# Dividing 96 hidden channels into column tiles of 64 and 32 in a four-layer image network on one core

**Trace summary.** How to read it: one execution, slowest core, us unless ns; L and a number is a source line. 1 busy time by engine, 2 the same in 40 slices (tenths; PEclk the granted TensorE clock), 3 DMA queues, 4 the chain that set the end, 5 groups by cost and what they waited for, 6 DMA issues and landing times. The chain is left out here.

```text
span 23594.6 us, 427591 instructions
## 1 busy us (share of the span) xinstructions
PE 21749.6 (92%) x136216; PEld 14150.0 (60%) x136216; DVE 15351.8 (65%) x23979; ACT 7709.1 (33%) x22312; POOL 10984.0 (47%) x8568
## 2 busy tenths in 40 slices
PE   6998998989989989899899898998998989899999
PEld 4664446567744465577444655775446557676667
DVE  4445665566679965666799656667996556666643
ACT  3553331145532211455322114553231112222222
POOL 0000000068866620688666206886662058787810
PEclk9999997999999989999999899999998999999999
DMA  3330002545533324455333244553332456666643
GB/s 88 68 70 30 31 31 67 120 106 115 116 84 98 97 83 118 108 115 115 85 97 96 82 118 108 116 115 86 98 97 81 116 122 142 131 139 134 138 86 72
DMA packets 883219, 2311.43 MB, mean 98 GB/s; under 512 B 258404, under 2 KB 510056, under 8 KB 763724
## 3 DMA queue, kind: packets, MB, share of 16 engines
q1 hardware_dynamic: 461904, 1363.08, 25.4%
q0 software_dynamic: 419840, 928.94, 15.8%
HBM read 1913.99 MB, written 385.13 MB: 97 GB/s over the span
## 5 line engine op out<-in xcount | busy, mean ns | idle before, releaser
L1749 POOL DMA_INDIRECT e_got<-table,e_idx x6144 | 7899.5, 1286 | 2836.9 <-issue 1673.8
L1765 POOL DMA_INDIRECT e_got<-table,e_idx x2048 | 2796.3, 1365 | 712.4 <-issue 539.3
L1158 DVE SCALAR_TENSOR_TENSOR b_acc<-b_z,b_dwc,b_acc 112x1024 f32<-112x1024 f32 x2112 | 2611.1, 1275 | 4.2
L285 PE MATMUL d_p<-d_xs,d_ws 125*96 125x512 f32 x9216 | 2477.4, 414 | 82.4 <-issue 59.3
L517 PE MATMUL a_p_qk<-a_wst,a_stack 125*128 125x192 f32 x12288 | 2467.9, 337 | 25.1 <-DMA a_stack<-in_xp 8.6
L1803 DVE TENSOR_TENSOR e_got<-e_got,e_wt 128x1536 f32<-128x1536 f32 x1024 | 1780.5, 1750 | 1053.0 <-DMA e_got<-table,e_idx 1049.7
L517 PEld LDWEIGHTS a_p_qk<-a_wst,a_stack 125*128 125x128 f32 x12288 | 2033.1, 192 | 422.9 <-issue 332.9
L971 PE MATMUL b_p_conv<-b_z,b_diag_a 64*64 64x512 f32 x19008 | 2277.8, 599 | 4.4 <-DVE b_g_a L1172 4.4
L953 PEld LDWEIGHTS b_p_z<-const,b_ym 128*66 128x66 f32 (+2 forms) x12672 | 1514.0, 172 | 1105.0 <-issue 889.5
L285 PEld LDWEIGHTS d_p<-d_xs,d_ws 125*96 125x96 f32 x9216 | 1477.9, 166 | 667.2 <-issue 88.8
L953 PE MATMUL b_p_z<-const,b_ym 128*66 128x128 f32 (+2 forms) x12672 | 1860.4, 286 | 15.3 <-ACT b_z L1070 15.3
(11 more groups left out here) (277 smaller groups left out, 38040.6 us busy)
## 6 DMA issues: line engine op xcount, KB each, us to landing
e_got<-table,e_idx POOLq DMA_INDIRECT x8192
b_x<-planes SPq DMA_DIRECT2D x264, 395.1 KB
a_stack<-in_xp SPq DMA_DIRECT2D x256, 387.0 KB
c_stack<-planes SPq DMA_DIRECT2D x256, 387.0 KB
d_stack<-planes SPq DMA_DIRECT2D x256, 387.0 KB
table<-i_acc SPq DMA_DIRECT2D x256, 384.0 KB, 2.3
b_xr<-planes SPq DMA_DIRECT2D x264, 197.5 KB
planes<-b_out SPq DMA_DIRECT2D x264, 197.5 KB
```

What stands on the lines that cost most here:

```text
L285: mm = pe.matmul(out, ws[i][:, dx, lo:hi], xs[j][:, r0:r0 + QROWS, dx:dx + W], start=(dx == i == j == 0), stop=False)
L1158: dve.scalar_tensor_tensor(out=a, in0=rows, scalar=dwc[0:M[D], D, k:k + 1], in1=a, op0=ALU.mult, op1=ALU.add).then_inc(chain, 1)
L1749: pool.indirect_dma_start(out=self.got[q][:, t, c * REC:(c + 1) * REC], out_offset=None, in_=self.flat, in_offset=bass.IndirectOffsetOnAxi ...
L1765: pool.indirect_dma_start(out=self.got[q][:, t, c * REC:(c + 1) * REC], out_offset=None, in_=self.flat, in_offset=bass.IndirectOffsetOnAxi ...
```

**Old kernel.**

| what | value |
|---|---|
| profiled execution | 23596.13 us (span 23594.6 us) |
| median of 3 runs | 23574.49 us |
| TensorE busy | 21749.6 us (92%) |
| VectorE busy | 15351.8 us (65%) |
| ScalarE busy | 7709.1 us (33%) |
| GpSimd busy | 10984.0 us (47%) |
| first image's front of layer 2 | 4193.6 to 4745 us |
| VectorE's waits there for the second product | 219.9 us |
| layer 3 of three images with gathers | about 19000 to 22570 us |
| layer 3 of the last image | 22580 to 23594 us |
| TensorE busy from 22700 to 23500 us | 798.51 of 800 us, granted clock 1.00 |
| a gather beside layer 3, shortest, mean | 944 ns, 1365 ns; 300 ns idle before one |
| product of VectorE, one a quarter strip (96x512) | 686 ns |

**Task.**

```
# layer 2, front: hidden width 48 + 48 = 96
h1  = gelu(conv3x3(x, w1_off) + b1_off)          # 48 channels
sub = conv1x1(h1, w2_off) + b2_off               # 4 numbers per pixel, make the box
m1  = gelu(conv3x3(x, w1_mod) + b1_mod)          # 48 channels
scale = conv1x1(m1, w2_mod) + b2_mod             # 48 numbers per pixel
...
# layer 3: HID = 96
h = einsum('bchw,oc->bohw', x, w_in)             # 192 channels
h = conv3x3_depthwise(h, w_dw)
x1, x2 = split(h, 2, axis=1)
h = gelu(x1) * x2                                # 96 channels
y = einsum('bchw,oc->bohw', h, w_out)            # 48 channels
y = irfft2(rfft2(8x8 patches of y) * fft_w)
```

**Modification.** The 96 hidden channels are divided into 64 and 32. The 64 of two pieces of the image stand side by side in the 128 columns of the array, and the 32 of four pieces. In the front, a strip's convolution is one round of four tiles of 32 columns, each over a quarter of the pixels, and two rounds of two tiles of 64 columns. The second product adds two matmuls into one bank for two blocks of 128 pixels, with weights that are zero for the other block. In layer 3, a big pass has 64 channels of x1 and the same 64 of x2 in one matmul of 128 columns, over half of the pixels of a half strip; the remaining 32 of x1 and of x2, over both halves, are four tiles of 32 columns in plain float32, straight from the stack. So a half strip has two big passes and one small. The pixels of a half are every second block of 16 columns. The upper and lower parts are made in two pieces a strip in place of four, gelu and product are six instructions a strip in place of four, of 64 partitions each in place of 96. SyncE's load of the next stack waits for the last convolution of the strip in place of the last split. The beats are spread over the new slots, 21.3 a strip as before.

```
# the front: TensorE
+                def sides(tiles, par):
+                    for dx in range(3):
+                        for out, lo, hi, row, side in tiles:
+                            pe.matmul(out, wst[:, dx, lo:hi], stack[par][:, row:row + 4, dx + WIDTH * side:dx + WIDTH * side + WIDTH],
+                                      start=(dx == 0), stop=False)
+                    for out, lo, hi, row, side in tiles:
+                        mm = pe.matmul(out, wrs[0:NREST, lo:hi], rest[par][0:NREST, row:row + 4, WIDTH * side:WIDTH * side + WIDTH],
+                                       start=False, stop=True)
+                    mm.then_inc(conv_ready, 1)
+                def second(n, par, h):
+                    pe.wait_ge(gelu_ready, n * PASSES + 2 + h)
+                    pe.wait_ge(s_copied, (n - 2) * 2 + h + 1)
+                    for y in range(4):
+                        to = p_s[par][h][:, 2 * y * NS:2 * (y + 1) * NS]
+                        pe.matmul(to, big[h][:, 128 * y:128 * y + 128], w2b[:], start=True, stop=False)
+                        mm = pe.matmul(to, small[par][:, 128 * y:128 * y + 128], w2s[:, 2 * h * NS:2 * (h + 1) * NS], start=False, stop=True)
                     mm.then_inc(second_done, 1)
                 def step(u, n, par, load, first):
                     pe.wait_ge(loaded[par], load * STACK_LOAD)
-                    for q in range(NQ):
-                        pe.wait_ge(gelu_ready, n * NQ + q - 1)
-                        conv_full(pe, p_g[q % 2][0:96, :], wst, wrs, stack[par], rest[par], q, 0, 96).then_inc(conv_ready, 1)
-                        if q:
-                            second(n, par, q - 1)
-                        elif not first:
-                            second(n - 1, 1 - par, NQ - 1)
+                    pe.wait_ge(gelu_ready, (n - 2) * PASSES + 1)
+                    sides([(p_m[par][32 * k:32 * k + 32, :], 64, 96, k // 2 * 4, k % 2) for k in range(4)], par)
+                    if not first:
+                        second(n - 1, 1 - par, 1)
+                    for h in range(2):
+                        pe.wait_ge(gelu_ready, (n - 1) * PASSES + 2 + h)
+                        sides([(p_g[h][64 * k:64 * k + 64, :], 0, 64, 4 * h, k) for k in range(2)], par)
+                    second(n, par, 0)
# layer 3: SyncE
-                        sp.wait_ge(lower_done, (first + s + 1) * (2 * NQ))
+                        sp.wait_ge(conv_ready, (first + s + 1) * SLOTS)
# layer 3: TensorE
+                def part(x, side):
+                    return x.rearrange("p y (t s x) -> p s y t x", s=2, x=16)[:, side]
+                def conv_big(out, lo, xs, xe, side, beats):
+                    for dx in range(3):
+                        for k, (i, j) in enumerate(HALVES):
+                            mm = pe.matmul(out, ws[i][:, dx, lo:lo + 128], part(xs[j][:, :, dx:dx + W], side), start=(dx == k == 0), stop=False)
...
+                    for i, j in HALVES:
+                        mm = pe.matmul(out, we[i][0:NREST, lo:lo + 128], part(xe[j][0:NREST, :, :], side), start=False, stop=(i, j) == HALVES[-1])
+                    mm.then_inc(conv_ready, 1)
+                def conv_small(bank, i, h, beats):
+                    tiles = [(bank[SMALL * k:SMALL * k + SMALL, :], HID * (k // 2) + BIG, k % 2) for k in range(4)]
+                    rows = slice(HROWS * h, HROWS * (h + 1))
+                    for dx in range(3):
+                        for out, lo, side in tiles:
+                            mm = pe.matmul(out, wst[:, dx, lo:lo + SMALL], part(stack[i][:, rows, dx:dx + W], side), start=(dx == 0), stop=False)
...
+                    for k, (out, lo, side) in enumerate(tiles):
+                        mm = pe.matmul(out, wrs[0:NREST, lo:lo + SMALL], part(rest[i][0:NREST, rows, 0:W], side), start=False, stop=True)
...
+                    mm.then_inc(conv_ready, 1)
-                        for t in range(HT):
-                            mm = pe.matmul(p_a[:, t * CP:(t + 1) * CP], g[1 - r % 2][:, h * HT + t, :], wo[:], start=True, stop=True)
+                        for t in range(HT // 2):
+                            to = p_a[:, 2 * t * CP:2 * (t + 1) * CP]
+                            pe.matmul(to, gb[1 - r % 2][:, h * (HT // 2) + t, :], wob[:], start=True, stop=False)
+                            mm = pe.matmul(to, gs[1 - r % 2][:, h * (HT // 2) + t, :], wos[:], start=False, stop=True)
+                    def conv(i):
+                        h, p = divmod(i, 3)
+                        bank = p_v[(2 * r + i) % 4]
+                        pe.wait_ge(lower_done, (n * 2 + h + 1) * 2)
+                        pe.wait_ge(g_ready, n * SLOTS + i - 3)
...
+                        if p < 2:
+                            conv_big(bank[:], BIG * p, xs[h], xe[h], p, (1, 3, 5, 7)[:count])
+                        else:
+                            conv_small(bank, r % 2, h, (0, 1, 2, 3)[:count])
# layer 3: ScalarE
+                    act.wait_ge(conv_ready, (w - 1) * 3)
+                    upper(act, xs[h][0][:], stack[k][:, HROWS * h:HROWS * (h + 1), :], upper_done)
...
+                        if front and i == 3 and more:
+                            act.wait_ge(loaded[1 - k], (b * U + v * 3 + (r + 1) // 2 + 1) * STACK_LOAD)
+                            take_upper(1 - k, n * 2 + 2, 0)
+                        if front:
+                            act.wait_ge(conv_ready, n * SLOTS + i + 1)
+                            act.wait_ge(g_ready, n * SLOTS + i - 2)
+                            bank, p = p_v[(2 * r + i) % 4], i % 3
+                            to, x1 = ((g1b[64:128, :], 0), (g1b[0:64, :], 64), (g1s[64:128, :], 0))[p]
+                            act.activation(to, bank[x1:x1 + 64, :], ACT.Gelu).then_inc(gelu_ready, 1)
# layer 3: VectorE
+                    def product(i):
+                        h, p = divmod(i, 3)
+                        dve.wait_ge(gelu_ready, n * SLOTS + i + 1)
+                        dve.wait_ge(a_ready, (n - 1) * 2)
+                        to, f, lo = ((gb, g1b, 64), (gb, g1b, 0), (gs, g1s, 64))[p]
+                        dve.tensor_tensor(to[k][lo:lo + 64].rearrange("p t (y x) -> p y t x", x=16)[:, HROWS * h:HROWS * (h + 1), :, :],
+                                          spread(p_v[(2 * r + i) % 4][lo:lo + 64, :]), spread(f[lo:lo + 64, :]), ALU.mult).then_inc(g_ready, 1)
```

More of the change, by code:

```diff
@@ L1418, in layer2_front @@
         folds, foldr = sb("folds", [CP, 3, NTOP]), sb("foldr", [CP, 3, NREST])
-        w2, b2 = sb("w2", [96, NS]), sb("b2", [128, NS])
+        w2b, w2s, b2 = sb("w2b", [128, 2 * NS]), sb("w2s", [128, 4 * NS]), sb("b2", [128, NS])
         cx, cy = sb("cx", [128, 2]), sb("cy", [128, H])
-        act1 = [sb(f"act1{i}", [96, QPX]) for i in range(2)]
+        big = [sb(f"big{h}", [128, QPX]) for h in range(2)]
+        small = [sb(f"small{i}", [128, QPX]) for i in range(2)]
         sub = sb("sub", [128, N2, NS])
@@ L1443, in layer2_front @@
         NCO = 30
+        PASSES, WIDTH = 3, W // 2
         nu0 = b * U + 2
@@ L1464, in _ @@
             def _(sp):
-                for t, v in ((w1[:], p["w1"]), (w2[:], p["w2"]), (b2[:], p["b2"].broadcast_to([128, NS])),
+                for t, v in ((w1[:], p["w1"]), (w2b[:], p["w2b"]), (w2s[:], p["w2s"]), (b2[:], p["b2"].broadcast_to([128, NS])),
                              (cx[:], p["cx"]), (cy[:], p["cy"].broadcast_to([128, H]))):
@@ L1498, in _ @@
             def _(pe):
-                for sem, k in ((conv_ready, NQ), (second_done, NQ)):
+                for sem, k in ((conv_ready, PASSES), (second_done, 2)):
                     start(pe, sem, k)
-                pe.wait_ge(weights_loaded, 16 * 5 * (b + 1))
+                pe.wait_ge(weights_loaded, 16 * 6 * (b + 1))
                 def begin(n0):
@@ L1526, in step @@
                     pe.wait_ge(loaded[par], load * STACK_LOAD)
-                    for q in range(NQ):
-                        pe.wait_ge(gelu_ready, n * NQ + q - 1)
-                        conv_full(pe, p_g[q % 2][0:96, :], wst, wrs, stack[par], rest[par], q, 0, 96).then_inc(conv_ready, 1)
-                        if q:
-                            second(n, par, q - 1)
-                        elif not first:
-                            second(n - 1, 1 - par, NQ - 1)
+                    pe.wait_ge(gelu_ready, (n - 2) * PASSES + 1)
[6 more added lines that the diff above has]
+                    second(n, par, 0)
                 pipeline(pe, begin, step)
-                second(b * S + 2 + S - 1, 1, NQ - 1)
+                second(b * S + 2 + S - 1, 1, 1)
             @block.scalar
             def _(act):
-                start(act, gelu_ready, NQ)
+                start(act, gelu_ready, PASSES)
                 def step(u, n, par, load, first):
[L1542 to L1546, removed]
+                    act.wait_ge(conv_ready, n * PASSES + 1)
+                    act.wait_ge(second_done, (n - 1) * 2)
```

(157 more changed lines are left out.)

36 lines of the change are left out of this document (18 added, 18 removed).

**Forecast.** The prediction took TensorE to bound the kernel where the change acts. Its terms, 400 (fronts) + 145 (last image) + 240 (other three images), sum to 785 us less, giving 22790 us, range 22620 to 23080.

**Outcome.** Change in run time: -1.0%.

The kernel with the change takes 23322.01 us (median; 23301.56 to 23344.81, 6 runs) against 23573.92 us before in the same comparison: a ratio of 0.9895, 95% interval 0.9882 to 0.9908. That is 252 us less, where 785 were forecast. The profiled execution has a span of 23279.5 us, 315 less than the one before; it was 41 us faster than the median after, and the profiled one before 22 us slower than its median.

A forecast was written before the change was run, and what follows sets the result against it.

The forecast's parts named there:

- 240 from the three joint images: Layer 3 beside the gathers: 430 us possible, 240 taken because of gathers, the earlier stack and two more VectorE products.
- 400 us from the front: Sampling front: three rounds of four steps instead of four, 3.4 us less a strip, 435 us over 128 strips, 400 taken.
- the second product, which was to stay at 3.3 us a strip: Front: the second product keeps its number of weight loads, so its 0.83 us a quarter strip stays.
- The fear that VectorE would set the pace: Front: VectorE, busy some 10 us a strip, must fit into 13.8, in lumps of a pair; 400 taken of 435 us.
- 145 us in the last image: Layer 3, last image: four big passes (11.5 us) and two small rounds (7.0) replace 23.0, 4.5 us less a strip.
- The stack now has to land half a strip sooner: Joint images of layer 3: one of the drags that lower 430 us to 240; no size of its own.
- The gathers hold the joint images up: Joint images: a gather needs at least 1.25 us, 21.3 a strip make 27 us, and their queue often stalls them.
- The prediction's rival, tiles that run in turn: Column tiles sharing 125 rows run in turn, small rounds cost four times as much, near 27400 us; slower had chance 0.04.

**Why the prediction was wrong.**

**The main cause.** The forecast of 785 us was 400 from the fronts, 145 from the last image and 240 from the three joint images, those whose layer 3 shares its time with the gathers. The whole gained 252 us: 331 by the front alone, 78 in the last image, and a loss of 156 in the joint images, which rose from 3546 to 3702 us. The change makes the split parts in halves of a strip, and puts the split of the next strip's first half into the fourth of six slots on ScalarE and VectorE, where it was in the seventh of eight. In the strip looked at, the stack's load was issued 7 us after the last strip's store and landed 17 us after its issue. ScalarE reached the split 9.5 us too soon, VectorE stood behind it, then the residual, then TensorE's inverse transform for 7.9 us. With the load taken out and all else left, these images took 3313 us, 389 less; in the kernel before the same cut was worth 24 us. With the load kept and the split moved to the last slot they took 3440 us, and the whole kernel 23077 us, against 23322 with the change as it is. With both edits it was 3419 us: in the last slot the load costs 20 us.

**"400 us from the front": the mechanism was right, the sum too high.** Tiles of 64 and of 32 columns over the same 125 rows run side by side: a round of four tiles took 3.58 us and one of two 3.50, where one tile of 96 columns took 3.48. The Trainium skill, "TensorEngine Tiling (Array Packing)", section "Overview", gives up to 2x for 64 columns and up to 4x for 32; this case's trace agrees: four tiles took 3.58 us together, and one tile of 96 columns with as many records of its own 3.48. A strip fell from 17.24 to 14.55 us, so 2.7 and not 3.4 a strip: the second product, which was to stay at 3.3 us a strip, takes about 3.9, and a round is up to 0.1 us longer. Over 128 strips that is some 345 us. With the front alone changed the kernel took 23252 us against 23583 in the same comparison, 331 less, and the stretch that holds the fronts shrank by 311 to 393 us in six profiled executions of that code. The fear that VectorE would set the pace did not come true: TensorE was busy for the whole of the window from 4190 to 4630 us (440.00 of 440.00 us), VectorE for 305.

**"145 us in the last image": half of it.** It fell by 78 us, from 1014 to 936, with TensorE busy for 696.86 of 700 us, so the path was named rightly and a term was mis-sized. A big pass was put at 2.87 us, as a pass of 96 columns, and takes 3.19. With contiguous halves in place of every second block of 16 pixels it takes 2.91, and the last image 901 us. So 35 of the missing 67 us are the strided read. The small rounds at 3.63 for 3.48 make another 10, the 0.04 us left of a big pass 5, and the product with w_out, 1.70 to 1.81 for 1.70 us, up to 7; some 10 us stay open.
**"The stack now has to land half a strip sooner": this is the step that failed; the right thing was named and not priced.** The prediction took it as one of several drags that together leave 240 of 430 us; it cost 389. By the slots it is a quarter of a strip sooner (from 6/8 to 3/6 of the strip), some 9 us. It could have been followed in the timeline before: SyncE issues the load after the store of the last strip, in both kernels. In one strip before, the load was issued at 20033.9 us and the split wanted it 27 us later, at 20060.6; in the strip told of under the main cause it was wanted 8 us after the issue and landed after 17. In two strips of three the stack's load also stood behind the boxes' store and load in SyncE's program, and was issued some 7 us after the strip's own store; no run moved it ahead of them. So the wait came in nearly every strip: 87 of 93 splits within the images stood, 7.5 us each, against 7 before.

**"The gathers hold the joint images up": not so.** With no stack to wait for the joint images take 3313 us, 233 less than before or 2.4 us a strip, just as much as the last image gained, which has no gathers (78 us in 32 strips). VectorE's waits for the gathers' data in these images were 423 us then, against 660 before, and a gather took 1.25 us in the mean, not 1.37. That 3313 is near the 3306 that the forecast amounts to is luck: the 430 us it started from were too high by the mis-sized passes, and the discount for drags came to the same.

**The clock.** It fell with the gaps: 0.95 to 0.90 granted over the joint images, and 0.94 with no load. So the wait costs more than its length. Before, TensorE was busy for 3190 and idle for 356 of 3546 us; after, for 3027 and 675 of 3702; with the load taken out, for 2942 and 371 of 3313. Of the 389 us that the load costs, 304 are idle time and 85 are busy time, the same 18326 matmuls taking longer. The small rounds stand first behind the gap: their records over 125 rows kept TensorE busy for 640 us, and with no load for 547. One of them took 4.82 us after a gap of 7.2 us, and 3.57 after one of 7.9 us, where a round with no gap before it takes 2.83.

**The other side.** The prediction's rival, tiles that run in turn, did not come true: a round of four took 3.58 us, not four times 3.48. (By the prediction's own terms it adds 4900 us, which gives some 27700, not 27400.) The risk that mattered was in the order of two other engines.

**What to carry to other kernels.**

When a change makes fewer and larger slots, each wait that stood late in the old order moves to another moment of it: list every wait on a DMA with the time between issue and landing, and see what stands behind it in the same engine's program. Shortening the limiting engine's work also takes time from each load that was hidden behind it. The split in the last slot, the better of the two placements tried, was not tried with an earlier load; issuing the stack's load ahead of the boxes' transfers, a third stack buffer, or loading a half stack as soon as its half strip is done, stay open.

**What the runs showed of the hardware.**

- A matmul of type float32r with a moving operand in blocks of 16 floats with equal gaps took 430 ns by its record (median) and 3.19 us for a pass of twelve; contiguous rows of 128 took 400 ns and 2.91 us.
- Weight loads of 110 ns for each of 32 records of a four-tile round (3.5 us in sum) fit within the 3.58 us in which the matmuls run, so they overlap matmuls, even though all column tiles use the same rows.
